# Routing and scatter one step earlier in an SSM-attention and top-1 MoE kernel, with the drain cut into pieces between the first expert tiles

**Profile.** One profiled execution on the slowest core, in us unless ns is written; L12 is line 12 of the kernel. 1 busy time (PEld: TensorE's weight loads), 2 busy tenths in 40 slices (PEclk: granted clock), 3 DMA queues, 4 the chain that ended last, 5 costly groups with the idle time before them and its releaser, 6 DMA issues.

```text
span 190.8 us, 3970 instructions
## 1 busy us (share of the span) xinstructions
PE 147.4 (77%) x885; PEld 131.7 (69%) x885; DVE 129.3 (68%) x555; ACT 113.8 (60%) x372; POOL 110.3 (58%) x137
## 2 busy tenths in 40 slices
PE   2669999999999998920499999999999999930000
PEld 2669999999999987920478787877877877610000
DVE  3851566898989898598848987677677677680000
ACT  2302668688878888681738437678678678563400
POOL 5402101415788887865787621865865865888740
PEclk9966999999999999995559999999999999995555
DMA  6789997899999936361676726676541111121300
GB/s 187 229 168 331 313 274 287 229 215 245 267 324 235 310 112 143 111 151 69 191 219 178 251 84 166 199 224 190 169 140 60 59 37 62 64 79 55 104 12 0
DMA packets 20794, 32.17 MB, mean 169 GB/s; under 512 B 3103, under 2 KB 15649, under 8 KB 20772
## 3 DMA queue, kind: packets, MB, share of 16 engines
q1 hardware_dynamic: 14992, 18.31, 32.2%
q0 software_dynamic: 4560, 12.62, 23.7%
q10 hardware_dynamic: 1220, 1.00, 2.4%
HBM read 18.11 MB, written 10.53 MB: 150 GB/s over the span
## 4 chain that ended last, share of the span: by engine, by line
PE 39%; issue 16%; DVE 16%; POOL 13%; ACT 6%; DMA 5%; POOLq 1%; SPq 0%; DVEq 0%; ACTq 0%
PE ps L940 13%; PE ps L1052 12%; POOL sorted_rows L448 6%; PE ps L1044 6%; POOL out L491 3%; DMA wz<-in_wdbc 3%; DMA out<-fout,token 2%; PE ps L1039 2%; PE ps L1032 2%; POOL rstd L433 2%; DVE x1p L610 2%; DVE stats L617 2%; DVE hid L877 2%; ACT silu_g L363 2%; ACT fxt L352 1%
## 5 line engine op out<-in xcount | busy, mean ns | idle before, releaser
L491 POOL DMA_INDIRECT out<-fout,token x39 | 38.6, 991 | 22.6 <-ACT fout L369 14.2
L1052 PE MATMUL ps<-w_gu,fxt 128*128 x156 | 41.8, 392 | 0.2 <-ACT fxt L352 0.2
L448 POOL DMA_INDIRECT sorted_rows<-rows,dest x32 | 33.8, 1056 | 13.2 <-issue 9.8
L1052 PEld LDWEIGHTS ps<-w_gu,fxt 128*128 128x128 f32 x156 | 30.4, 197 | 4.7 <-issue 0.6
L369 ACT ACTIVATE fout<-x2p,fnm,frs 128x256 f32<-128x256 f32 x39 | 23.1, 595 | 11.3 <-DMA out<-fout,token 7.4
L363 ACT ACTIVATE silu_g<-ps,fr 128x128 f32<-128x128 f32 x39 | 14.3, 367 | 20.2 <-PE ps L1052 20.2
L877 DVE SCALAR_TENSOR_TENSOR hid<-ps,fr,silu_g 128x128 f32<-128x128 f32 x39 | 13.6, 349 | 17.6 <-ACT silu_g L363 17.3
L1044 PE MATMUL ps<-w_dn,hidt 128*128 x78 | 24.6, 400 | 0.0
L293 ACT ACTIVATE az<-ps 128x256 f32<-128x256 f32 x32 | 12.0, 382 | 20.7 <-PE ps L945 20.7
L940 PE MATMUL ps<-wz_hi,xh 128*128 128x306 f32 x64 | 16.3, 337 | 0.7 <-DVE wz_lo L544 0.7
L312 ACT ACTIVATE rows<-x1p,nmr,rstd 128x256 f32<-128x256 f32 x32 | 16.6, 595 | 0.0
(11 more groups left out here) (159 smaller groups left out, 356.7 us busy)
## 6 DMA issues: line engine op xcount, KB each, us to landing
fr<-sorted_rows SPq DMA_DIRECT2D x39, 129.0 KB, 2.5
xts<-in_xt SPq DMA_DIRECT2D x8, 512.0 KB, 7.7
xbo<-in_x SPq DMA_DIRECT2D x8, 512.0 KB, 7.9
xbo<-bo_rows POOLq DMA_DIRECT2D x8, 512.0 KB, 6.7
w_gu<-in_wgu SPq DMA_DIRECT2D x8, 256.0 KB, 5.3
sorted_rows<-empty_row SPq DMA_DIRECT2D x8, 129.0 KB
w_dn<-in_wdn SPq DMA_DIRECT2D x8, 128.0 KB, 5.8
out<-fout,token POOLq DMA_INDIRECT x39, 2.5
```

The lines of the kernel that those rows point to most:

```text
L448: pool.indirect_dma_start(sorted_rows[:, :], bass.IndirectOffsetOnAxis(dest[:, k.slot, b:b + 1], axis=0), rows[:, k.slot, b, :], None).the ...
L491: pool.indirect_dma_start(out[:, :], bass.IndirectOffsetOnAxis(token[:, half, i:i + 1], axis=0), fout[:, old % RO, :], None, bounds_check= ...
L1052: mm = pe.matmul(ps[:, h, 0:2 * F], fxt[:, cur % RT, kc, :], w_gu[:, bass.ds(experts[cur], 1), kc, :].rearrange("p a n -> p (a n)"), start ...
```

**Timings so far.**

| | before |
| --- | --- |
| time, median of 3 runs | 192.3 us (192.02 to 193.34) |
| the profiled execution: time, span | 192.5 us, 190.8 us |
| PE busy | 147.4 us, 77% of the span |
| VectorE (DVE) busy | 129.3 us, 68% |
| ScalarE (ACT) busy | 113.8 us, 60% |
| GpSimd (POOL) busy | 110.3 us, 58% |
| chain that ended last, by engine | PE 39%, issue 16%, DVE 16%, POOL 13%, ACT 6%, DMA 5% |

**Reference program.**

```python
# layer 1: state-space attention, then layer norm
delta = softplus(x @ Wd + bd);  dbar = mean(delta, -1)
Bt, Ct = x @ Wb + bb, x @ Wc + bc
h_t = h_{t-1} * (1 - dbar_t) + dbar_t * Bt_t * sigmoid(mean(A, 0))   # scan over time
x = layernorm(x + (sum(h * Ct, -1) * x) @ Wo + bo)
# layer 2: top-1 mixture of experts, then layer norm
logits = x @ gate_w.T;  rw = sigmoid(max(logits));  sel = argmax(logits)
xs = x * rw                        # each token goes to its expert sel only
y = (xs @ w_up[sel].T * silu(xs @ w_gate[sel].T)) @ w_down[sel].T
x = layernorm(x + y)
```

**Modification.**

- **Routing.** Logits, the largest logit, the one-hot choice and the ranks of chunk k are made in step k; before, in step k+1. The two logit operations go from GpSimd to VectorE.
- **Scatter.** The rows of chunk k-1 are scattered in step k (before: k-2), and each of the four scatters waits for its own batch's normalization. ScalarE's four normalizations stand between its exponentials and logarithms.
- **Lists.** The list of the first 13 tiles is made at the head of step 6 (before: at its end), from ranks that TensorE makes a step earlier.
- **Drain.** The engines leave the steps one step sooner; the rest (for VectorE the scan, residual, statistics and routing of the last chunk too) is laid between expert tiles 0 to 6, in seven pieces.
- **Expert tiles.** The turned tile uses one PSUM bank instead of two; the output lag is 11 tiles instead of 10; output buffers are 8 instead of 4; VectorE's scaled mean (fnm) stands first in its tile step; the sigmoid of the last two chunks is made by GpSimd's power (before: of the last one).

```diff
-    RF, RP, RO, RT = 20, 16, 4, 4
+    RF, RP, RO, RT = 20, 16, 8, 4
...
-    RES_LAG, NMR_LAG, OUT_LAG = 3, 7, 10
+    RES_LAG, NMR_LAG, OUT_LAG = 3, 7, 11
...
+    def copy_bcd(k):
+        act.wait_ge(bcd_ready, k.n + 1)
+        act.activation(bcd[:, k.slot, :, :], ps[0:Q, 6, 0:3 * P].rearrange("q (a t) -> q a t", a=3), ACT.Copy)\
+           .then_inc(bcd_copied, 1)
+
     def step(k):
         f, ff, p1 = k.plus(1), k.plus(2), k.plus(-1)
+        front, back = f.within(0, CH), p1.within(0, CH)
         if k.within(0, CH):
-            act.wait_ge(bcd_ready, k.n + 1)
-            act.activation(bcd[:, k.slot, :, :], ps[0:Q, 6, 0:3 * P].rearrange("q (a t) -> q a t", a=3), ACT.Copy)\
-               .then_inc(bcd_copied, 1)
-        if f.within(0, CH):
+            copy_bcd(k)
+        if front:
             exp_z(f, 0)
             absolute_z(f, 1)
+        if back:
+            router_exp(p1)
+            normalize(p1, [0])
+        if front:
             log_z(f, 0)
+        if back:
+            normalize(p1, [1])
+        if front:
             exp_z(f, 1)
+        if back:
+            normalize(p1, [2])
+        if front:
             log_z(f, 1)
+        if back:
+            normalize(p1, [3])
         if ff.within(0, CH):
             absolute_z(ff, 0)
-        if p1.within(0, CH):
-            router_exp(p1)
-            normalize(p1)
     step(Step(0, -2, R1))
     act.wait_ge(setup_mm, 3)
     act.activation(sig_a[:, 0:1], ps[0:Q, 7, 0:1], ACT.Exp, scale=-1.0 / D).then_inc(setup_act, 1)
-    for n in range(-1, CH):
+    for n in range(-1, CH - 1):
         step(Step(0, n, R1))
...
         for b in batches:
+            pool.wait_ge(norm_ready, k.n * NB + b + 1)
...
+    def router_power(k):
+        pool.wait_ge(rw_t_ready, k.n + 1)
+        pool.wait_ge(rw_1_ready, k.n - 1)
+        pool.tensor_tensor(rw_e[:, k.slot, :], euler[:, :], rw_t[:, k.slot, :], ALU.pow).then_inc(rw_pow_ready, 1)
+
     def step(k):
-        f, ff, p1, p2 = k.plus(1), k.plus(2), k.plus(-1), k.plus(-2)
+        f, p1 = k.plus(1), k.plus(-1)
         if p1.within(0, CH):
             rstd_of(p1)
-        if on_idle_pool(ff):
-            split_lo(ff)
         add_bo(f)
-        logits_of_products(k)
-        if p2.within(0, CH):
-            scatter(p2)
+        if p1.within(0, CH):
+            scatter(p1)
...
+    def logits_of_products(k):
         dve.wait_ge(s_copied, k.n + 1)
...
+        dve.wait_ge(z_copied, (k.n + 1) * 2)
+        wait(dve, logits_ready, k.n)
+        dve.tensor_tensor(lg1[:, k.slot, :, :], zs[:, k.slot, :, 2 * N + E:2 * N + 2 * E], per_expert(s_tok[:, k.slot, :]), ALU.mult).then_inc(lg1_ready, 1)
+
+    def logits_sum(k):
+        dve.wait_ge(lg1_ready, k.n + 1)
+        wait(dve, cand_ready, k.n - 1)
+        dve.tensor_tensor(logits[:, k.slot, :, :], lg1[:, k.slot, :, :], zs[:, k.slot, :, 2 * N:2 * N + E], ALU.add).then_inc(logits_ready, 1)
+
+    def residual(k, b):
+        if b == 0:
+            dve.wait_ge(s_copied, k.n + 1)
+            dve.wait_ge(bo_added[k.n % RX], 16 * (k.n // RX + 1))
+            wait(dve, norm_ready, (k.n - 1) * NB)
+        dve.wait_ge(wo_ready, k.n * NB + b // 2 * 2 + 2)
+        dve.scalar_tensor_tensor(x1p[:, k.slot, b, :], ps[:, 2 + 2 * k.slot + b // 2, b % 2 * D:(b % 2 + 1) * D],
+                                 s_tok[:, k.slot, b:b + 1], xbo[:, k.n % RX, b, :], ALU.mult, ALU.add).then_inc(x1p_ready, 1)
+
+    def residual_and_route(k):
+        logits_of_products(k)
+        residual(k, 0)
+        logits_sum(k)
+        residual(k, 1)
+        route_top(k)
+        residual(k, 2)
+        route_cand(k)
+        residual(k, 3)
+        route_first(k)
+
+    def statistics(k):
         for b in range(NB):
             dve.wait_ge(x1p_ready, k.n * NB + b + 1)
             dve.bn_stats(stats[:, k.slot, b, :], x1p[:, k.slot, b, :]).then_inc(stats_ready, 1)
+            if b == 0:
+                route_pick(k)
+            elif b == 2:
+                route_onehot(k)
...
     def step(k):
-        f, ff, p1, p2 = k.plus(1), k.plus(2), k.plus(-1), k.plus(-2)
-        front, back = f.within(0, CH), k.within(0, CH)
+        f, ff, p1 = k.plus(1), k.plus(2), k.plus(-1)
+        front, back, prev = f.within(0, CH), k.within(0, CH), p1.within(0, CH)
         if split_here(ff):
             split_hi(ff)
-        if p2.n == CUT - 1:
+        if p1.n == CUT - 1:
             dve.wait_ge(ranks_ready, CUT)
             link(dve.tensor_copy(tiles_i[:, :], ps[:, 7, ENDS:ENDS + E]))
-        if p2.within(0, CH):
-            places(p2)
+        if prev:
+            places(p1)
+        if k.n == CUT + 1:
+            list_full_tiles()
         if split_here(ff) and not on_idle_pool(ff):
             split_lo(ff)
-        if p2.within(0, CH):
-            destinations(p2)
+        if prev:
+            destinations(p1)
+            neg_mean_rstd(p1)
+            route_logit(p1)
+            integer_destinations(p1)
         if back:
             scan_inputs(k)
-        if back:
             scan(k)
-        if p2.within(0, CH):
-            integer_destinations(p2)
-        if back:
             scan_times_c(k)
-        if p1.within(0, CH) and back:
-            neg_mean_rstd(p1)
+        if prev:
+            router_weight_1(p1)
         if back:
             copy_s(k)
+        if prev:
+            router_weight(p1)
         if front:
...
         if back:
-            residual_stats(k)
+            residual_and_route(k)
+            statistics(k)
...
-        if p1.within(0, CH):
-            route_earlier(p1)
-        if p1.within(0, CH):
-            router_weight_1(p1)
         if back:
+            route_earlier(k)
             dve.wait_ge(stats_ready, (k.n + 1) * NB)
             mean_var(k)
-        if p1.within(0, CH):
-            router_weight(p1)
-        if back:
             variance_eps(k)
-        if k.n == CUT + 1:
-            list_full_tiles()
...
-    for n in range(-1, CH):
+    for n in range(-1, CH - 1):
         step(Step(0, n, R1))
     def drain(t):
...
         if t == 0:
             places(p1)
             destinations(p1)
+            scan_inputs(k)
             integer_destinations(p1)
-            route_top(k)
-            route_cand(k)
-            route_first(k)
+            scan(k)
+            neg_mean_rstd(p1)
+            scan_times_c(k)
+            route_logit(p1)
+        elif t == 1:
+            copy_s(k)
+            residual_and_route(k)
+            router_weight_1(p1)
             route_pick(k)
-        elif t == 1:
+            router_weight(p1)
+            route_onehot(k)
+        elif t == 2:
+            for b in range(NB):
+                dve.wait_ge(x1p_ready, k.n * NB + b + 1)
+                dve.bn_stats(stats[:, k.slot, b, :], x1p[:, k.slot, b, :]).then_inc(stats_ready, 1)
+            route_earlier(k)
+            dve.wait_ge(stats_ready, (k.n + 1) * NB)
+            mean_var(k)
+            variance_eps(k)
+        elif t == 3:
+            leave_out_listed()
+        elif t == 4:
+            places(k)
+            destinations(k)
             neg_mean_rstd(k)
             route_logit(k)
-            route_onehot(k)
-            route_earlier(k)
-        elif t == 2:
-            leave_out_listed()
-            router_weight_1(k)
-            router_weight(k)
-        elif t == 3:
-            places(k)
-            destinations(k)
             integer_destinations(k)
             count_rest()
-        elif t == 4:
+        elif t == 5:
             list_past(NA, ST)
-        elif t == 5:
+            router_weight_1(k)
+        elif t == 6:
+            router_weight(k)
             list_sources(NA, ST, rest_no[:, :])
             list_experts(NA, ST)
     def ffn_step(t):
         cur, res, std = t, t - RES_LAG, t - NMR_LAG
+        if 0 <= std < ST and group(std)[3]:
+            g, half, i, _ = group(std)
+            dve.wait_ge(frs_ready, g + 1)
+            if g >= RG:
+                dve.wait_ge(fout_ready, done_with(g - RG))
+            dve.scalar_tensor_tensor(fnm[:, half, 0:i + 1], fmv[:, half, 0:i + 1, 0], -1.0, frs[:, half, 0:i + 1], ALU.mult, ALU.mult)\
+               .then_inc(fnm_ready, 1)
...
     def ranks(k):
+        pe.wait_ge(s_copied, k.n + 1)
         pe.wait_ge(onehot_ready, k.n + 1)
...
+    def turn_bcd(k):
+        pe.wait_ge(delta_ready, (k.n + 1) * 2)
+        wait(pe, bcd_copied, k.n)
+        pe.transpose(ps[:, 6, 0:P], bcd_tok[:, k.slot, 0:2, :].rearrange("p c q -> p (c q)"), ident[:, :])
+        for i in (1, 2):
+            tr = pe.transpose(ps[0:Q, 6, i * P:(i + 1) * P], bcd_tok[:, k.slot, i, :], ident[:, :])
+        tr.then_inc(bcd_ready, 1)
+
+    def products_with_c(k):
+        pe.wait_ge(hc_ready, k.n + 1)
+        wait(pe, place_ready, k.n)
+        pe.matmul(ps[:, 7, 0:NB], hc[:, k.slot, :], batch_sel[:, :], start=True, stop=True).then_inc(s_ready, 1)
+
     def step(k):
-        f, ff, p1 = k.plus(1), k.plus(2), k.plus(-1)
+        f, ff = k.plus(1), k.plus(2)
```

(135 more changed lines are left out.)

3 lines of the change are left out of this document (removed).

**After the run.** The kernel now needs 1.8% more time.

The changed kernel takes 195.9 us (median of 4 runs, 195.28 to 196.18); the kernel before takes 192.16 us (median of 4 runs, 191.75 to 193.34). The ratio is 1.018 with a 95% interval of 1.0128 to 1.0232. The change makes the kernel slower by about 3.7 us.

What follows compares the result with a forecast made beforehand. The prediction took latency at the seam between the stages to bound the kernel. Its terms, -11.5 + 3.5 + 6 + 1.3 - 2.7, summed to -3.4 us: 188.9 us, between 185.5 and 193.5.

Steps and rivals of the forecast that it cites:

- list a step sooner, two chunks not ahead of the tiles: Before the first expert tile: first product about 8.6 us earlier, some 3 us more without two chunks' products and ranks: -11.5.
- longer steps: In the steps: routing stands between scan result and ranks, scatter waits for it; six steps grow about 0.6 us each: +3.5.
- drain between the first tiles: Between the first seven tiles: four residuals at 475 ns, as much for statistics, scan and routing, plus engine waits: about +6.
- stall in a group of tiles gone: In expert tiles: earlier scaled mean removes 0.31 us issue and 0.36 us ScalarE per four-tile group, some four groups: -2.7.
- output lag of 11: Behind the last tile: the longer lag leaves one more output scatter of 991 ns and its issue: +1.3.
- The rival: In the steps: loop through scatter, rstd, scan, router weight adds 1.5 us six times; about 194.5 us; slower by over 1%: 0.16.
- The seam: Between the routing steps and the expert tiles: the first expert product was to come 11.5 us earlier.
- The two small terms: In the expert tiles and behind the last one: stall removed by the earlier scaled mean -2.7, longer output lag +1.3.

**Why the prediction was wrong.**

The forecast was 188.9 us, 3.4 us faster; the kernel became 3.7 us slower, 195.9 us. The prediction added five terms. The rows of the two profiles give each its measured size:

| term | forecast | measured | from (us) |
| --- | --- | --- | --- |
| list a step sooner, two chunks not ahead of the tiles | -11.5 | -9.7 | products with C of chunk 6 to tile 0: 5.26 and 14.95 |
| longer steps | +3.5 | +6.8 | products with C from chunk 0 to chunk 6: 57.84 and 51.07 |
| a later start in this execution | none | +0.9 | products with C of chunk 0: 30.82 and 29.89 |
| drain between the first tiles | +6 | +7.5 | tile 0 to tile 12: 30.64 and 23.11 |
| stall in a group of tiles gone | -2.7 | -3.4 | tile 12 to tile 38: 42.61 and 46.05 |
| output lag of 11 | +1.3 | +1.5 | tile 38 to the last output: 19.45 and 17.97 |
| sum | -3.4 | +3.6 | span 194.4 and 190.8 |

The products with C are TensorE's short products that end a chunk's scan. The later start goes with the execution and not with the change: with rstd moved, which alters nothing up to there, chunk 0's products come at 29.91 us, and TensorE's first products run at half the rate up to 19.2 us in this execution, up to 17.7 us in that of the kernel before.

**The main cause is the longer steps, and of them the loop through rstd.** The step that failed is "I expect each of six steps to grow by about 0.6 us: +3.5". A step grew from 51.07 / 6 = 8.51 us to 57.84 / 6 = 9.64 us, 1.13 us each, 6.8 us in all. The change closes a loop through rstd, the layer norm's reciprocal standard deviation, which GpSimd makes by a power: the scaled mean needs rstd and stands ahead of the scan, the router weight behind the scan's result, the scatter behind the router weight, and GpSimd makes the next rstd only behind all four scatters. One turn of it, from rstd to rstd, takes 9.83 us. With rstd moved ahead of the last scatter, and nothing else touched, the kernel took 191.66 us, 0.9942 of the kernel before (0.991 to 0.9975), where the change as made has 1.018. In the rows the six steps then take 54.49 us in place of 57.84: the loop is worth 3.4 us, and without it the change is a gain of about 0.6%. With GpSimd's order left alone and the scaled mean put behind the scan, a step fell likewise, from 9.52 to 8.88 us over the first four steps; so it is the loop and not GpSimd's amount of work.

**The rival was named but made too unlikely.** The prediction's other side said just this: a loop through scatter, rstd, scan and router weight, 1.5 us a step and about 194.5 us, with slower by over 1% at 0.16. The loop came, in four of the six steps. Steps grew by 1.13 us in all, and half of that is left when the loop is open (54.49 / 6 = 9.08 us, 0.57 us over before). That this half is of the size of the forecast 0.6 us is in part luck: it is 1.16 us in the first step, 0.97 us in the fifth and 0.25 to 0.40 us in the four others. With rstd moved, VectorE is idle only 0.40 us in a step and TensorE 0.45 us; putting VectorE's one-hot ahead of the statistics, so that dependent operations stand one behind another, lengthened the step by a further 0.24 us. So VectorE's sequence sets the step then. That routing in the step of its own scan, the prediction's reason, is what made it longer than before was not shown.

**The seam was right in kind, 1.8 us too large.** A list a step earlier and two chunks out of the way were to bring the first tile 11.5 us sooner; from the products with C of chunk 6 to the first tile it takes 9.7 us less than before. What releases the tile is ScalarE, which ends its last softplus and normalizations at 91.6 us and loads a function table before it copies the tile at 92.94 us; the prediction had let the list and the scatters set it. These were close behind: the tile was loaded at 92.12 us and turned by 92.78 us, so a faster ScalarE alone would have brought 0.16 us. When the scaled mean and the router's logit were put behind the scan, ScalarE waited 1.28 us for the logit in the last step, and of about 3.2 us saved in the steps only 1.7 us reached the first tile. The Trainium skill, ScalarE: Activation LUTs, section "What ACT_TABLE_LOAD costs", gives 1283 ns for the load and a further 1380 ns for ScalarE to empty; the trace agrees on the load (1.28 us) and shows 0.01 to 0.02 us on either side of it, so no such emptying behind the load or ahead of it.

**The drain cost 1.5 us more than forecast.** Part of it is a wait of ScalarE between the copies of tile 0 and tile 1, in program order (start, length, [idle before, releaser], after the change):

```profile
92.94 0.38 ACT L369 ACTIVATE fxt<-ps 128x256 f32<-128x256 f32 x1
97.49 0.48 ACT L326 ACTIVATE bcd<-ps 64x384 f32<-64x384 f32 x1 [4.17 <-PE ps L1016]
97.88 0.36 ACT L369 ACTIVATE fxt<-ps 128x256 f32<-128x256 f32 x1
```

The last chunk's scan inputs are copied ahead of tile 1, and TensorE turns them only behind tile 0 and a set of ranks, at half clock (0.50 in 92 to 102 us). So tile 1's product starts 4.92 us behind tile 0's, where it was 2.28 us before the change. The end of the drain is the last chunk's way to tile 13 (chain that ended last):

```profile
118.65 2.44 DMA sorted_rows<-rows,dest
...
121.60 2.06 DMA fr<-sorted_rows
...
123.70 0.44 PE ps L1073 x2
```

TensorE turns tile 13 ahead of tile 12's product, so the last scatter's landing and the tile's load hold it up. The stretch from tile 0 to tile 12 was 30.6 to 30.9 us in all five versions with this drain, whatever the steps took: the drain neither absorbs nor adds to what the steps lose. That is why the steps' time reached the end in full. How the 1.5 us divide between these waits was not measured.

**The two small terms held in size.** From tile 12 on TensorE runs 1.64 us a tile (42.61 / 26) against 1.77 us, and the chain no longer leaves it between groups of four tiles. The forecast gave this to the earlier scaled mean; the same change doubled the output buffers, and ScalarE's idle time for a transfer to the output ahead of its normalizations fell from 7.4 to 2.6 us. No run takes the two apart, so the reason is not shown. Behind the last tile it takes 1.5 us more, which was laid to the longer lag and not tested by itself.

**What to carry to other kernels.**

When work is brought a step sooner in a software pipeline, write down each cycle that it closes through the engines' program orders and add up its rows, issue gaps and handoffs included: a cycle longer than the step becomes the step. An operation of 1 us that a scan waits for does not belong behind four scatters of 1 us each on the same queue; one move in that queue was worth 3.4 us of steps here. A growth of the step counts in every step, a gain at the seam once: 1.13 us six times took back 6.8 of 9.7 us.

**What the runs showed of the hardware.**

GpSimd's power of 128x4 took 1.04 to 1.09 us in six of eight rows of the kernel before. It took 1.42 to 1.44 us in the other two and 1.30 to 1.54 us in five of the changed kernel's eight, which all run beside VectorE's subtraction of two 128x1024 operands (1.23 us), and 2.02 and 2.03 us in two steps of the kernel with rstd moved and the logits back on GpSimd; an issue of a scatter beside the same subtraction took 1.37 us in place of 0.97 us. In step 6 of the changed kernel, which has no such subtraction, the power took 1.05 us. The Trainium skill, GPSIMD Engine Reference, section "1. Specifications", says that GpSimd's way to SBUF is shared with VectorE and that VectorE's instructions with two SBUF inputs contend for it; the rows agree, though no run here isolates it.
